# Eight-core ViT tower: the Silu gate moved behind the query's copy, the folded bias written with the folded weight, folds one turn earlier, and a written-out end

## What was changed

It has four parts. (1) The gate's bank moves from the first delta bank to the upper half of the query's bank. ScalarE runs Silu after it has copied the query, VectorE multiplies and adds the residual after the second half of the update, and GpSimd, ScalarE and TensorE take their parts of the second layer norm at other places of the turn. (2) The bias of a folded unit is no longer copied aside and added by two transposing matmuls in every feed-forward: ScalarE computes a bias column in three small steps and adds it in the copy of the folded unit, and the normalised row gets 0.5 added to its first feature in each half (`feature`), which two steps of that column take off again. (3) Folds start one turn earlier (unit u in turn u + 2), keys 5 to 7 come later, the scores of chunks 2 and 3 use another bank, and the squares of the keys are written in order and read with a stride instead of the reverse. (4) The loop stops at turn 15. The rest is written out, with units 14 and 15 in the two delta banks, the last step's transposed rows and output in the update's bank, and the layer norm of steps 14 and 15 by bn_stats on VectorE.

```diff
-FOLD_TURN = 2
-FOLD_CUT = 6
-LAST_TURN = STEPS + 4
+DEVIATIONS = {m + 3: [m] for m in range(STEPS)}
+NORMALISE = {m + 4: [m] for m in range(STEPS)}
+FOLD_TURN = 1
+FOLD_CUT = 5
+TAIL_UNIT = UNITS - 2
+TAIL_CUT = 6
+LATE = 14
...
-        gate_b = del_b[0][:, DIM:2 * DIM]
+        gate_b = qry_b[:, DIM:2 * DIM]
...
+            return fold_b if u < TAIL_UNIT else del_b[u - TAIL_UNIT]
...
                 for k in range(KT):
-                    mm(mix_b[:, 0:DIM], xn2T[:, m % RING, k * P:(k + 1) * P], wc[:, g % WC_RING, k, :], start=(k == 0), stop=False,
-                       skip_group_check=True)
-                for h in range(KT):
-                    last = tr(mix_b[:, h * P:(h + 1) * P], bc_col[:, g, h:h + 1].broadcast_to([P, P]), stop=True)
+                    last = mm(y_bank(m), xn2T[:, m % RING, k * P:(k + 1) * P], wc[:, g % WC_RING, k, :],
+                              start=(k == 0), stop=(k == KT - 1), skip_group_check=True)
...
@@ TensorE, end of a turn
-                if before is not None:
-                    turn_fold(before)
-                if has(n - 3):
-                    turn_normal(n - 3)
+                for m in NORMALISE.get(n, []):
+                    turn_normal(m)
                 if has(n + 1):
                     query(n + 1)
+                if before is not None and n < STEPS - 1:
+                    turn_fold(before)
                 for i in KEYS_END.get(n, []):
                     keys(i)
+            fold(14, 0, OT)
+            turn_fold(13)
+            feed_forward(11)
+            turn_normal(12)
+            fold(15, 0, TAIL_CUT)
+            turn_fold(14)
+            fold(15, TAIL_CUT, OT)
+            feed_forward(12)
+            turn_normal(13)
+            feed_forward(13)
+            turn_normal(14)
+            turn_normal(15)
+            turn_fold(15)
+            feed_forward(14)
+            feed_forward(15)
...
@@ ScalarE, gate and copy of a folded unit
-                if has(m + 2):
-                    act.wait_ge(outer_done, two(m + 2, 0))
                 fn(gate_b, read_sum[:, m % 2], ACT.Silu).then_inc(silu_ready, 1)
...
-                fn(wcT[:], fold_b[:, 0:DIM], ACT.Copy).then_inc(part_ready, 1)
...
+                fn(bias_col[:, 0:1], unit_bank(u)[:, DIM:DIM + 1], ACT.Identity, bias=b2g[:, g, h:h + 1]).then_inc(bias_ok, 1)
+                act.wait_ge(bias_ok, 3 * u + 1)
+                fn(bias_col[:, 1:2], unit_bank(u)[:, 0:1], ACT.Identity, scale=-0.5, bias=bias_col[:, 0:1]).then_inc(bias_ok, 1)
+                act.wait_ge(bias_ok, 3 * u + 2)
+                fn(bias_col[:, 2:3], unit_bank(u)[:, P:P + 1], ACT.Identity, scale=-0.5, bias=bias_col[:, 1:2]).then_inc(bias_ok, 1)
+                act.wait_ge(bias_ok, 3 * u + 3)
+                fn(wcT[:], unit_bank(u)[:, 0:DIM], ACT.Identity, bias=bias_col[:, 2:3]).then_inc(part_ready, 1)
...
@@ VectorE, in a turn
-                if has(n - 2):
-                    gated(n - 2)
-                    residual(n - 2)
                 if has(n - 1):
                     read_out(n - 1, 0)
+                if has(n - 6):
+                    add_output(n - 6)
                 if has(n):
                     outer(n, 1)
...
+                if has(n - 2):
+                    gated(n - 2)
+                    residual(n - 2)
                 if has(n - 1):
                     read_out(n - 1, 1)
...
@@ VectorE, the written-out end
+            read_out(STEPS - 1, 0)
+            gated(14)
+            residual(14)
+            add_output(10)
+            read_out(STEPS - 1, 1)
+            late_moments(14)
+            gated(15)
+            residual(15)
+            late_moments(15)
+            add_output(11)
+            late_normalise(14)
+            late_normalise(15)
+            add_output(12)
+            late_take(13)
+            add_output(13)
+            late_take(14)
+            late_take(15)
+            add_output(14)
+            add_output(15)
```

More of the change, by code:

```diff
@@ L44 @@
 REHEARSALS = 9
-KEYS_MID = {1: [5], 2: [6]}
-KEYS_END = {0: [4], 2: [7], 3: [8]}
-SUM_TURNS = {0: [3], 1: [4], 2: [5, 6], 3: [7], 4: [8]}
+KEYS_MID = {3: [7]}
+KEYS_END = {0: [4], 1: [5], 2: [6], 3: [8]}
+SUM_TURNS = {0: [3], 1: [4], 2: [5], 3: [6, 7], 4: [8]}
 EXP_TURNS = {0: 1, 3: 2}
@@ L155, in vit_tower_kernel @@
         wcT = sb("wcT", [P, DIM])
-        bc_col = sb("bc_col", [P, GROUPS, KT])
+        bias_col = sb("bias_col", [P, 3])
+        feature = sb("feature", [P, 1])
         wc = sb("wc", [P, WC_RING, KT, DIM])
         warm = sb("warm", [P, 1])
+        late_raw = sb("late_raw", [P, 2, 6])
+        late_mom = sb("late_mom", [P, 2, 2])
         upd = pb("upd", [P, HALF])
         del_b = [pb("del0", [P, 512]), pb("del1", [P, 512])]
-        gate_b = del_b[0][:, DIM:2 * DIM]
         rec_b = pb("rec_b", [P, 512])
         qry_b = pb("qry_b", [P, 512])
+        gate_b = qry_b[:, DIM:2 * DIM]
         mix_b = pb("mix_b", [P, 512])
@@ L177, in vit_tower_kernel @@
         ident_ok = sem("ident_ok")
-        warm_ok = sem("warm_ok")
+        late_bn, late_moments_ok, late_var, late_rstd = sem("late_bn"), sem("late_moments_ok"), sem("late_var"), sem("late_rstd")
+        late_xn2, late_xn2T = sem("late_xn2"), sem("late_xn2T")
+        warm_ok, bias_ok = sem("warm_ok"), sem("bias_ok")
         row_sum_ok, centred_ok = sem("row_sum_ok"), sem("centred_ok")
@@ L214, in key_bank, with unit_bank, normal_bank, y_bank @@
             return bank[:, 0:(KEYS[i][1] - KEYS[i][0]) * DIM]
+        def unit_bank(u):
+            return fold_b if u < TAIL_UNIT else del_b[u - TAIL_UNIT]
+        def normal_bank(m):
+            return upd[:, 0:DIM] if m == STEPS - 1 else rec_b[:, DIM:2 * DIM]
+        def y_bank(m):
+            return upd[:, 2 * DIM:3 * DIM] if m == STEPS - 1 else mix_b[:, 0:DIM]
+        def score_bank(c):
+            return fold_b if c < 2 else mix_b
         block = ctx.enter_context(nc.Block())
@@ L245, in _ @@
                 load_group(g)
-            for turn in range(LAST_TURN + 2):
+            for turn in range(STEPS + 6):
                 m = turn - 6
@@ L271, in _ @@
             nc.gpsimd.memset(ones[:], 1.0).then_inc(ident_ok, 1)
-            gp.wait_ge(ident_ok, 7)
+            nc.gpsimd.memset(feature[:], 0.0).then_inc(ident_ok, 1)
+            gp.wait_ge(ident_ok, 8)
+            nc.gpsimd.memset(feature[0:1, :], 0.5).then_inc(ident_ok, 1)
+            gp.wait_ge(ident_ok, 9)
             def exponential(b):
@@ L338, in _ @@
             unit_key(1)
-            for n in range(LAST_TURN + 1):
+            for n in range(STEPS):
                 if has(n - 1):
                     query_product(n - 1, 1)
-                if has(n - 3):
-                    layer_norm2(n - 3)
                 if n in WEIGHT_TURNS:
@@ L353, in _ @@
                     query_product(n, 0)
+                for m in DEVIATIONS.get(n, []):
+                    layer_norm2(m)
                 if n not in (0, 2) and has(n + 2):
@@ L361, in _, with late_norm @@
                     exponential(EXP_TURNS[n])
+            def late_norm(m):
+                i = m - LATE
+                gp.wait_ge(late_moments_ok, i + 1)
+                tt(ve2[:, m:m + 1], late_mom[:, i, 1:2], eps1[:], ALU.add).then_inc(late_var, 1)
+                gp.wait_ge(late_var, i + 1)
+                tt(rstd2[:, m:m + 1], ve2[:, m:m + 1], mhalf[:], ALU.pow).then_inc(late_rstd, 1)
+            query_product(STEPS - 1, 1)
+            layer_norm2(13)
+            late_norm(14)
+            late_norm(15)
         @block.tensor
@@ L402, in score @@
                     pe.wait_ge(e_ready, c)
+                    if c > 1:
+                        pe.wait_ge(key_ready, c + 3)
                 pe.wait_ge(xt_in[c], 16)
                 for k in range(KT):
-                    last = mm(fold_b[:, 0:CHUNK * P], tw1[:, k, :], xt[:, k, lo * P:hi * P], start=(k == 0),
+                    last = mm(score_bank(c)[:, 0:CHUNK * P], tw1[:, k, :], xt[:, k, lo * P:hi * P], start=(k == 0),
                               stop=(k == KT - 1))
@@ L411, in energies @@
                 for i in range(CHUNK):
-                    last = mm(fold_b[:, i:i + 1], th[:, i * P:(i + 1) * P], tw2, start=(i == 0), stop=True,
+                    last = mm(score_bank(c)[:, i:i + 1], th[:, i * P:(i + 1) * P], tw2, start=(i == 0), stop=True,
                               skip_group_check=True)
@@ L432, in keys @@
                     pe.wait_ge(key_ready, i)
+                if i in (5, 6):
+                    pe.wait_ge(e_ready, i - 2)
                 for s in range(lo, hi):
@@ L443, in value @@
                     pe.wait_ge(outer_done, two(n - 1, h))
-                if n > 2 and h == 0:
-                    pe.wait_ge(h2_ready, n - 2)
                 last = project(del_b[h][:, 0:P], "v", n, slice(h * P, (h + 1) * P), stop=(n == 0))
@@ L462, in retrieved @@
                     pe.wait_ge(dT_out, two(n - 1, 0))
-                    if has(n - 4):
```

(110 more changed lines are left out.)

12 lines of the change are left out of this document (4 added, 8 removed).

## The computation

```python
# x: (16, 1, 1024, 256); 16 steps, 1024 lanes
h = (x * softmax(tanh(x @ W1 + b1) @ W2 + b2, axis=1)[..., None]).sum(axis=1)   # softmax over an axis of length 1
# attention over the 16 steps, state S of 32 blocks of 8 x 8 for each lane
k, v, q = (layernorm(h) @ W.T for W in (W_k, W_v, W_q))
for t in range(16):
    kn = k[t] / (norm(k[t]) + 1e-6)                      # norm in each block of 8
    delta = v[t] - einsum('bnij,bnj->bni', S, kn)
    S = tanh(S + einsum('bni,bnj->bnij', delta, kn))
    Sq = einsum('bnij,bnj->bni', S, q[t])
    out[t] = Sq * silu(Sq)
h = h + out
# feed-forward with 8 groups of 2 steps each, no function between its two products
h = h + ((layernorm(h) @ W1[g].T + b1[g]) @ W2[g].T + b2[g])
```

## The kernel as it stood

| what | us |
|---|---|
| median of three runs (lowest to highest) | 219.43 (218.28 to 220.48) |
| the profiled execution's own time | 220.5 |
| its span on core 4, the slowest | 218.7 |
| shortest span among its cores (core 5) | 211.2 |
| busy in the span: TensorE, VectorE, GpSimd, ScalarE | 190.1, 154.8, 146.4, 128.9 |
| folds on TensorE (256 matmuls) | 60.8 |
| the last product of state and query ends at | 192.64 |

### One profiled run, no edit

One profiled execution on the slowest core, in us unless ns is written; L12 is line 12 of the kernel. 1 busy time (PEld: TensorE's weight loads), 2 busy tenths in 40 slices (PEclk: granted clock), 3 DMA queues, 4 the chain that ended last, 5 costly groups with the idle time before them and its releaser, 6 DMA issues.

```text
span 218.7 us, 3220 instructions; the slowest of 8 cores (211.2 to 218.7 us)
## 1 busy us (share of the span) xinstructions
PE 190.1 (87%) x1026; PEld 155.1 (71%) x1026; DVE 154.8 (71%) x231; ACT 128.9 (59%) x315; POOL 146.4 (67%) x118
## 2 busy tenths in 40 slices
PE   6499799786888648999999999999999999696994
PEld 6367596666676537987878787787878787474772
DVE  2059978969487593869798888979897797814301
ACT  2139916867464875674847577575746667443550
POOL 1000589984679793799898989889898988530000
PEclk9979979999799995999999999999999999979999
DMA  6999999400000037000920370083028000000002
GB/s 125 222 264 360 295 294 318 179 39 3 0 1 0 0 93 294 0 0 0 366 72 0 123 288 24 0 311 124 2 74 335 27 1 24 1 24 24 28 24 72
DMA packets 7015, 24.24 MB, mean 111 GB/s; under 512 B 852, under 2 KB 3030, under 8 KB 4950
## 3 DMA queue, kind: packets, MB, share of 16 engines
q1 hardware_dynamic: 6848, 23.90, 32.8%
q10 hardware_dynamic: 150, 0.13, 0.2%
HBM read 21.93 MB, written 2.10 MB: 110 GB/s over the span
## 4 chain that ended last, share of the span: by engine, by line
PE 36%; DVE 20%; ACT 18%; issue 18%; DMA 4%; POOL 1%; DVEq 1%; ACTq 0%; SPq 0%
PE mix_b L498 8%; DVE read_sum L907 7%; PE fold_b L514 7%; DVE upd L889 6%; PE mix_b L418 5%; DMA xt<-x_cols 4%; ACT dev L686 4%; PE rec_b L369 3%; PE fold_b L405 3%; PE qry_b L418 3%; DVE h L923 2%; DVE del L913 2%; PE fold_b L369 2%; ACT del L676 2%; PE mix_b L369 2%
## 5 line engine op out<-in xcount | busy, mean ns | idle before, releaser
L328 POOL TENSOR_TENSOR out_prod<-state,qry 128x1024 f32<-128x1024 f32 x32 | 67.0, 2093 | 5.5 <-DVE read_sum L907 3.4
L317 POOL TENSOR_TENSOR ret_prod<-state,key 128x1024 f32<-128x1024 f32 x30 | 59.2, 1975 | 14.3 <-ACT state L661 13.7
L514 PE MATMUL fold_b<-w1g,w2g 128*128 128x257 f32 x256 | 60.8, 382 | 0.8 <-ACT wc L721 0.7
L514 PEld LDWEIGHTS fold_b<-w1g,w2g 128*128 128x128 f32 x256 | 47.3, 193 | 7.2 <-issue 1.6
L889 DVE SCALAR_TENSOR_TENSOR upd<-del,gain_sq,key 128x1024 f32<-128x1024 f32 x32 | 40.8, 1275 | 2.2 <-PE del L369 2.1
L907 DVE TENSOR_REDUCE read_sum<-out_prod 128x128 f32<-128x1024 f32 x32 | 38.7, 1212 | 0.0
L900 DVE TENSOR_TENSOR state<-state,upd 128x1024 f32<-128x1024 f32 x30 | 36.6, 1221 | 1.0
L369 PE MATMUL rec_b<-ident,ret_prod 128*128 128x128 f32 x240 | 33.7, 286 | 1.4 <-POOL ret_prod L317 0.9
L369 PEld LDWEIGHTS rec_b<-ident,ret_prod 128*128 128x128 f32 x240 | 28.4, 147 | 9.2 <-POOL ret_prod L317 6.8
L661 ACT ACTIVATE state<-state 128x1024 f32<-128x1024 f32 x30 | 31.6, 1052 | 2.2 <-DVE state L900 2.2
L913 DVE TENSOR_TENSOR del<-read_sum,del 128x256 f32<-128x256 f32 x16 | 6.9, 429 | 34.0 <-ACT del L676 34.0
(11 more groups left out here) (105 smaller groups left out, 254.7 us busy)
## 6 DMA issues: line engine op xcount, KB each, us to landing
w1g<-ffn_w SPq DMA_DIRECT2D x8, 1028.0 KB, 4.9
w2g<-ffn_w SPq DMA_DIRECT2D x8, 1024.0 KB, 7.7
xt<-x_cols SPq DMA_DIRECT2D x4, 512.0 KB, 11.4
x<-x_rows SPq DMA_DIRECT2D x4, 512.0 KB, 10.7
out<-h SPq DMA_DIRECT2D x16, 128.0 KB, 1.7
wk_rows<-w_k SPq DMA_DIRECT2D x1, 256.0 KB, 3.1
wv_rows<-w_v SPq DMA_DIRECT2D x1, 256.0 KB, 9.9
wq_rows<-w_q SPq DMA_DIRECT2D x1, 256.0 KB, 10.8
```

The costliest lines, as they stand in the source:

```text
L317: tt(ret_prod[:, h].rearrange("p (c i) -> p c i", i=BLK), state[:, (n - 1) % 2, h].rearrange("p (c i) -> p c i", i=BLK), key[:, n, h * HKE ...
L328: tt(out_prod[:, h].rearrange("p (n i j) -> p j n i", i=BLK, j=BLK), state[:, n % 2, h].rearrange("p (j n i) -> p j n i", j=BLK, i=BLK), q ...
L514: last = mm(fold_b[:, 0:DIM + 1], w2g[:, g % RING, o, h * P:(h + 1) * P], w1g[:, g % RING, o, :], start=(o == 0), stop=(o == OT - 1), skip ...
```

## A guess before measuring

Busy TensorE and GpSimd were taken to bound the steady turns, three folds in sequence the end. Gains of 13 (end) + 2.6 (turns) - 1.6 (early turns) = 14 took 219.4 to 205.4 us, range 200.5 to 210.5.

## Timing with the edit

Change in run time: -5.0%.

The changed kernel takes 208.78 us (median of four runs, 206.89 to 209.43) against 219.43 us for the kernel before (median of three; 219.95 is the median of all four); the ratio is 0.950, with a 95% interval from 0.940 to 0.961. The gain is about 11 us; 14 were forecast. Its profiled execution took 208.14 us, its span on the slowest core is 206.3 us.

The account below looks back on a forecast made before the run.

Parts of the forecast that it names:

- the end: After turn 15: one of three folds moves into the loop, the other two get own banks; a gain of 13 us.
- the early turns: Early turns of the loop: they take in the extra fold of 3.72 us, partly in TensorE's idle time; 1.6 us charged.
- Silu's wait: Steady turns: ScalarE's Silu no longer waits on the outer product; with the bias transposes gone, 9.5 instead of 9.74 us.
- The steady turns: Turns of the loop: 9.5 instead of 9.74 us each, GpSimd keeping 9.02 us of work; 2.6 us over 11 turns.
- The sum: TensorE's work from about 185.7: two folds of 3.72, five feed-forwards, 2 us of transposes; about 14.5 us, to 200.2.
- The way to a slower time: Every turn: longer folded-unit copy and later fold delay ScalarE's delta copy, over 1 us a turn, giving about 222; chance 0.02.

## Review

### Why the prediction was right on the time, and wrong in the size of its parts

The forecast was 205.4 us in a range of 200.5 to 210.5; 208.78 was measured. The direction and the range held. Part of that is luck: the end was forecast 3.8 us too short and the early turns 2.4 us too long (by the least of eight cores), and these errors work against each other. The parts, one by one:

**The main cause.** The largest single part of the gain is the new place of the gate and of the second layer norm, with the addition of an output moved ahead of the second outer product. These three moves, put alone into the kernel before, with its bias transposes, late folds and one fold bank left as they were, take the time to 210.2 us, a ratio of 0.957 to the kernel before, where the whole change reaches 208.8 and 0.950. Which of the three counts for how much was not separated. The forecast named Silu's wait in one clause and priced it, with the bias, at 0.24 us a turn. In fact the moves act in every stretch: 3.0 us in turns 0 to 6 (79.1 to 76.1), 1.8 in the eight steady turns, 1.0 inside turn 15 and 2.1 in the end (30.5 to 28.4). These are 7.9 us, by the least of eight cores; the 9.2 us between the medians of the times (219.4 and 210.2) also hold the starts and the clock dips of single cores, which were not separated. The early part can be read from ScalarE's order. ScalarE's timeline between turns 3 and 4 of the kernel before (core 3):

```profile
69.80 0.65 ACT L648 ACTIVATE key<-mix_b 128x512 f32<-128x512 f32 x1
...
70.56 0.51 ACT L686 ACTIVATE dev<-h,nmean 128x256 f32<-128x256 f32 x1
...
71.40 0.37 ACT L676 ACTIVATE del<-read_sum 128x256 f32<-128x256 f32 x1
71.70 0.26 ACT L653 ACTIVATE deltaT<-rec_b 128x128 f32<-128x128 f32 x1
```

and TensorE's matmul that needs that copy:

```profile
72.01 0.33 PE L369 MATMUL del<-ident,deltaT 128*128 128x128 f32 x1 [1.71 <-ACT deltaT L653]
```

The deviations and Silu stand between the copy of the keys and the copy of the delta, on which the recurrence hangs, and TensorE stands idle 1.71 us. With the gate and the norm moved alone, the same core's ScalarE shows:

```profile
66.76 0.64 ACT L648 ACTIVATE key<-mix_b 128x512 f32<-128x512 f32 x1
67.59 0.28 ACT L653 ACTIVATE deltaT<-rec_b 128x128 f32<-128x128 f32 x1 [0.19 <-PE rec_b L369]
```

Turn 4 falls from 12.7 to 11.4 us on this core.

**The steady turns: size right, reason wrong.** 9.5 us a turn was forecast for 9.74, and 9.53 came. But the forecast took 0.22 us of bias transposes and Silu's wait together, and took TensorE to be full because it was busy 29.18 of 30 us. Its amount of work was not what held the turn: the kernel before followed a loop over the addition of an output, the feed-forward, ScalarE's copies, the deviations, Silu, gate, residual and reduction. The chain that ended last, on core 4, shows it, 9.75 us from one addition to the next:

```profile
161.11 0.43 DVE h L923
...
161.68 1.10 PE mix_b L498 x4
...
164.03 0.61 ACT dev L686 x2
...
164.87 0.38 ACT del L676
...
166.22 1.13 DVE read_sum L907
...
170.86 0.43 DVE h L923
```

In the kernel before, either saving alone ends at the same 9.53 us: without the bias transposes, with the gate in its old place, 9.53; with the gate moved and the transposes kept, 9.53; and the changed kernel, with both, 9.53. The two do not add. Where the gate is moved, a loop over GpSimd fits the 9.53 us: two products of state and key, one of state and query, the norm's root and the key without a gap (7.05 us), then TensorE's sums and back over ScalarE's copy and tanh (2.48 us). The changed kernel's chain also runs over TensorE's turn with its fold matmuls; with one of them moved out of that loop, by putting six instead of five ahead of the next sums, the turn stayed at 9.53 and only the loop over GpSimd was left to explain it. In the kernel with the gate moved alone (core 3) the same five pieces stand between these two rows, again without a gap and with a wait of 0.43 us:

```profile
139.25 1.97 POOL L317 TENSOR_TENSOR ret_prod<-state,key 128x1024 f32<-128x1024 f32 x1 [0.45 <-ACT state L661]
...
148.78 1.96 POOL L317 TENSOR_TENSOR ret_prod<-state,key 128x1024 f32<-128x1024 f32 x1 [0.43 <-ACT state L661]
```

This is read from the traces; no run shortened that loop. Without the bias transposes and with the gate in its old place, the turn is the old loop less 0.22 us (9.75 - 0.22 = 9.53); that it meets the other figure looks like chance, and stays open.

The new order of TensorE's turn still needs the transposes gone: with two matmuls of zeros in their place the changed kernel has turns of 9.71 us and takes 212.4.

The Trainium skill, "Perfetto Trace Analysis", section "Identifying the Most-Contended Engine", says that the busy share of matmuls is no good measure of how close TensorE is to its limit. The traces here agree: 97% busy before did not keep the turn from getting shorter with the same matmuls in it, and 95% busy after comes with a turn that is no shorter than at 99%.

**The end: 13 us forecast, 9.5 measured on the slowest cores (8.0 by the least of eight).** This is the step that failed. The sum counted two folds as TensorE's remaining work behind turn 15's delta. It read the folds that stood in the way after turn 15 in the kernel before (units 13 to 15) and passed over the one that starts right behind the delta:

```profile
185.19 3.65 PE L514 MATMUL fold_b<-w1g,w2g 128*128 128x257 f32 x16
```

That is unit 12; four units lay behind the delta, not three, so with folds one turn earlier three are left: 3 x 3.7 us, and six feed-forwards where five were counted. Behind turn 15's delta TensorE needs 20.1 us (183.64 to 203.74) on the slowest core of the changed kernel, where 14.5 and 2.5 of waits were forecast. The forecast end was 205.5 - 186.76 = 18.7 us on the slowest core; 22.5 came where it had been 31.9, 3.8 more than forecast, the size of one fold (3.65 to 3.72). That TensorE's work sets most of it is shown by putting all folds one turn later again: 3.4 us more. The banks of their own were rightly seen as needed, and are worth 4.4 us with the order that was tried: with units 14 and 15 back in the fold bank the end takes 26.9 us and the kernel 214.0. The bias transposes cost the end 1.3 us when two matmuls of zeros take their place. These parts overlap, and they are not a full account of the end: its layer norm of steps 14 and 15 was not tested alone.

**The early turns: 1.6 us charged, 0.8 gained (1.8 by the medians of the eight cores).** Opposite terms were hidden here. The fold moved into the early turns costs 4.2 us there (with all folds a turn later turns 0 to 6 take 74.1 instead of 78.3 us), more than the 3.4 us that it saves in the end. The forecast charged 1.6 for it, on the ground that TensorE had idle time; the fold stands in TensorE's order between pieces of the recurrence, which would keep it out of that idle time, but no run tests this. The earlier folds bring nothing that these runs can tell: 0.950 without them, 0.950 with them. What hid the loss is, first, the moved gate and norm, which take 3.0 us from the same turns, and then 2.0 us more (76.1 to 74.1) between the kernel with those moves alone and the changed kernel with its folds a turn later. These 2.0 us belong to the other parts of the change, among them the later keys, the squares written in order and the other bank for the scores; no run separates them.

**The way to a slower time did not occur.** It was feared that the longer copy of a folded unit would delay the copy of the delta in every turn. ScalarE's three small steps are there (22.63 us busy in 30 against 19.34), but with them the steady turn is 9.53 us, as in the kernel with the gate moved alone, which does without them.

### What to carry to other kernels

Before adding up savings in a periodic schedule, find the second loop: here two independent savings each took the turn from 9.75 to 9.53 us and together no further. Look at what an in-order engine runs just ahead of the copy that the recurrence waits for; moving side work was worth more here (219.4 to 210.2 us) than removing matmuls (to 215.0). When work is moved from the end into the loop, count what is left behind the last critical instruction from the timeline, and charge the full length of the piece where it lands, unless that place is shown to be idle.

### What the runs showed that was not expected

In the end, with the gate moved alone, 2.1 us go without any change to the folds. In the kernel before TensorE waited 2.06 us for VectorE's addition of an output, which stood behind gate, residual and both reductions (core 4), and then 1.46 us for the next one (core 3, where the first wait is 2.06 us too):

```profile
190.90 1.99 PE L498 MATMUL mix_b<-wc,xn2T 128*128 128x256 f32 x4 [2.06 <-DVE h L923]
```

```profile
196.42 1.10 PE L498 MATMUL mix_b<-wc,xn2T 128*128 128x256 f32 x4 [1.46 <-DVE h L923]
```

The new order runs that addition ahead of the second outer product, and with it alone neither wait is left. From the start of the fold behind the last delta to the end of the span core 3 then takes 28.6 us instead of 32.1, which is 3.5 us, the sum of the two waits. The table above gives part of this to turn 15, because the last outer product itself starts sooner.

TensorE at 99% busy and at 95% busy gave the same steady turn of 9.53 us. In the changed kernel TensorE has less to do in a turn and waits more: the difference came back as a wait for GpSimd's product, 0.48 us in each turn. With six fold matmuls ahead of the sums instead of five that wait is 0.26 us a turn (1.8 us in seven turns), and the turn is still 9.53 us.
